# Two-layer convolution and routed-expert network on one core: order of first units, unit tables in pairs, and work moved between ScalarE and VectorE

## What was changed

Five edits that do not depend on each other; what is computed stays the same.

1. The tables are two, `tab_ex` and `tab_ga`, with the entries of a pair next to each other. One load of eight registers takes the place of two loads of four, on TensorE and on VectorE.
2. At the start of each layer's experts TensorE runs `turn(0)`, the table load, `hidden(0)`, `hidden(1)`, `turn(1)`, `hidden(2)`, `turn(2)`.
3. `b1_low(1)` and `split_b2()` stand between `add_batch(0)` and `add_batch(1)`.
4. In `norm_tokens` VectorE normalises the last three tiles of each batch, right after it has computed the shift; ScalarE the first six. Signs 0 and 1 stand ahead of the first copy, each later one behind every second copy.
5. PReLU's first batch is cut in three pieces of 384 columns, one a group, and the transposes wait by piece. On ScalarE the first four pieces stand ahead of the first copies.

Two semaphores of constants are also joined into one (`table_const`).

The order in the diff is: tables, pieces of PReLU, ScalarE's `norm_tokens` and order, VectorE's `route`, `sort_tokens` and `norm_tokens`, TensorE's `transpose_batch`, `experts` and `norm_tokens`.

```diff
-        tab_e = sb("tab_e", [1, NU], I32)
...
+        tab_ex = sb("tab_ex", [1, 2 * NU], I32)
+        tab_ga = sb("tab_ga", [1, 2 * NU], I32)
...
-        def table_values(engine, table, u, most):
+        def table_values(engine, table, u, most, most_first):
             n = min(4, NU - u)
             _, values = nc.values_load_multi_w_load_instructions(
-                table[0:1, u:u + n], engines=[engine], min_val=0, max_val=most,
+                table[0:1, 2 * u:2 * (u + n)], engines=[engine], min_val=0, max_val=most,
...
-            return values
+            first = [nc.s_assert_within(x, 0, most_first, ...) for x in values[0::2]]
+            return first, values[1::2]
...
+        PRELU = [(u * GT * P, (u + 1) * GT * P) for u in range(GPB)] +\
+                [(n * TB * P, (n + 1) * TB * P) for n in range(1, NBATCH)]
+        def piece_of(u):
+            return u if u < GPB else GPB - 1 + u // GPB
...
-                    for j in range(TB):
+                    for j in range(TB - GT):
...
-                for b in range(B):
+                def sign(b):
                     nc.scalar.activation(signs[:, b, 1:1 + H, 1:1 + W], ..., ACT.Sign, ...)
+                sign(0)
+                sign(1)
                 for j in range(NCH):
                     sc.wait_ge(conv_ready, j + 1)
                     nc.scalar.activation(slab_b[:, j * CH:(j + 1) * CH], bank_conv[j % 2][:, 0:CH], ACT.Copy)
+                    if j % 2 == 0 and j // 2 + 2 < B:
+                        sign(j // 2 + 2)
...
-            prelu_batch(0)
-            prelu_batch(1)
+            for n in range(GPB + 1):
+                prelu_piece(n)
             copy_tokens(1, 0)
-            prelu_batch(2)
+            prelu_piece(GPB + 1)
             copy_tokens(1, 1)
-            prelu_batch(3)
+            prelu_piece(GPB + 2)
             copy_tokens(1, 2)
...
                     add_batch(0)
+                    b1_low(1)
+                    split_b2()
                     add_batch(1)
...
-                if l == 0:
-                    b1_low(1)
-                    split_b2()
                 batch_stats(l, 2)
...
-                TS(tab_e[:], unit_row[:, 1, :], float(P), None, ALU.mult)
+                TS(tab_ex[:, 0::2], unit_row[:, 1, :], float(P), None, ALU.mult)
...
+                    v.wait_ge(scale1, n + 1)
+                    for j in range(TB * (n + 1) - GT, TB * (n + 1)):
+                        ins = TS(tok_b[:, j, :], tok[:, j, 0:C], rstd[:, j:j + 1], shift[:, j:j + 1], ALU.mult, ALU.add)
+                    ins.then_inc(xn1_last, 1)
...
                 for u in range(GPB * n, GPB * n + GPB):
+                    if l == 1:
+                        pe.wait_ge(stream[1], piece_of(u) + 1)
+                        pe.wait_ge(prelu_ready, piece_of(u) + 1)
...
-                for i in range(3):
-                    turn(i)
+                turn(0)
                 pe.wait_ge(table_ready, 4 * (l + 1))
...
                 units(0)
-                for u in range(3):
-                    hidden(u)
+                hidden(0)
+                hidden(1)
+                turn(1)
+                hidden(2)
+                turn(2)
...
+                    if u % GPB == GPB - 1:
+                        pe.wait_ge(xn1_last, n + 1)
+                    else:
+                        pe.wait_ge(xn1_ready, (TB - GT) * n + (u % GPB + 1) * GT)
```

More of the change, by code:

```diff
@@ L290, in metaformer_kernel @@
         ENG = mybir.EngineType
-        def table_values(engine, table, u, most):
+        def table_values(engine, table, u, most, most_first):
             n = min(4, NU - u)
             _, values = nc.values_load_multi_w_load_instructions(
-                table[0:1, u:u + n], engines=[engine], min_val=0, max_val=most,
+                table[0:1, 2 * u:2 * (u + n)], engines=[engine], min_val=0, max_val=most,
                 skip_runtime_bounds_check_because="the table's entries are clamped to this range")
-            return values
+            first = [nc.s_assert_within(x, 0, most_first, skip_runtime_bounds_check_because=
+                                        "the table's entries are clamped to this range") for x in values[0::2]]
+            return first, values[1::2]
         BEHIND = 22
@@ L458, in class_tables @@
             def class_tables():
-                pool.memset(in_class[:], 0.0).then_inc(class_const, 1)
-                pool.wait_ge(class_const, 1)
+                pool.memset(in_class[:], 0.0).then_inc(table_const, 1)
+                pool.wait_ge(table_const, N_FOLD + 1)
                 for a in range(E - 1):
                     n = E - 1 - a
-                    pool.memset(in_class[:, a * NCLS + COL0[a]:a * NCLS + COL0[a] + n], 1.0).then_inc(class_const, 1)
+                    pool.memset(in_class[:, a * NCLS + COL0[a]:a * NCLS + COL0[a] + n], 1.0).then_inc(table_const, 1)
                     if a % 2 == 0:
@@ L468, in class_tables @@
                         first, step = (a + 1) * NCLS + COL0[a] + n - 1, NCLS - 1
-                    pool.memset(in_class[:, first:first + (n - 1) * step + 1:step], 1.0).then_inc(class_const, 1)
+                    pool.memset(in_class[:, first:first + (n - 1) * step + 1:step], 1.0).then_inc(table_const, 1)
             def fold_tables():
-                pool.memset(fold64[:], -WS_ / C).then_inc(fold_const, 1)
+                pool.memset(fold64[:], -WS_ / C).then_inc(table_const, 1)
                 pool.tensor_tensor(pick[:], ident16[0:B1K, 0:E], ident16[0:B1K, 32:32 + E], ALU.add)\
-                    .then_inc(fold_const, 1)
-                pool.wait_ge(fold_const, 2)
+                    .then_inc(table_const, 1)
+                pool.wait_ge(table_const, 2)
                 pool.affine_select(out=fold64[:], in_=fold64[:], compare_op=ALU.not_equal, fill=WS_ - WS_ / C, base=0,
-                                   pattern=[[-1, P]], channel_multiplier=1).then_inc(fold_const, 1)
-                pool.tensor_scalar(pick[:], pick[:], 1.0 / C, None, ALU.mult).then_inc(fold_const, 1)
+                                   pattern=[[-1, P]], channel_multiplier=1).then_inc(table_const, 1)
+                pool.tensor_scalar(pick[:], pick[:], 1.0 / C, None, ALU.mult).then_inc(table_const, 1)
             def pick_table():
@@ L1063, in pair_codes @@
                 v.wait_ge(consts, N_CONSTS)
-                v.wait_ge(class_const, N_CLASS)
+                v.wait_ge(table_const, N_FOLD + N_CLASS)
                 weighted = work[:, 0:E * NCLS]
@@ L1270, in norm_tokens, with prelu_piece @@
                 TT(bn2[:, 6:7], par[:, 34:35], bn2[:, 3:4], ALU.mult).then_inc(bn2_ready, 1)
-            def prelu_batch(n):
-                cols = slice(CPB * n * CH, CPB * (n + 1) * CH)
+            def prelu_piece(n):
+                cols = slice(*PRELU[n])
                 STT(out=slab_c[:, cols], in0=slab_b[:, cols], scalar=bn2[:, 2:3], in1=slab_c[:, cols],
@@ L1310, in _ @@
             v.wait_ge(bn2_ready, 1)
-            for n in range(NBATCH):
-                prelu_batch(n)
+            for n in range(len(PRELU)):
+                prelu_piece(n)
             route(1)
@@ L1448, in fold_w1 @@
                 if q == 0:
-                    pe.wait_ge(fold_const, N_FOLD)
+                    pe.wait_ge(table_const, N_FOLD)
                     pe.wait_ge(bias_ready, (1, 3)[l])
@@ L1535, in units @@
                 def units(u):
-                    for k, (e, x) in enumerate(zip(table_values(ENG.PE, tab_e, u, (E - 1) * P),
-                                                   table_values(ENG.PE, tab_x, u, (NT - 1) * 2 * P))):
+                    for k, (e, x) in enumerate(zip(*table_values(ENG.PE, tab_ex, u, (NT - 1) * 2 * P, (E - 1) * P))):
                         e_of[u + k], x_of[u + k] = e, x
-                for i in range(3):
-                    turn(i)
+                turn(0)
                 pe.wait_ge(table_ready, 4 * (l + 1))
```

28 lines of the change are left out of this document (11 added, 17 removed).

## The program it belongs to

```
x = x + conv0(_ln_c(x))                     # dilated depthwise taps, two 1x1 mixes
t = tokens(x);  t = t + ffn0(_ln_t(t))      # layer 0
x = x + conv1(_ln_c(x))                     # binary 3x3 convolution, below
t = tokens(x);  t = t + ffn1(_ln_t(t))      # layer 1

def ffn(x, gate_w, gate_b, w1, b1, w2, b2): # 8 experts, the best two of each token
    weights = softmax(x @ gate_w + gate_b); keep the top 2
    h = gelu(x @ w1[e] + b1[e]);  y = sum over kept e of weight * (h @ w2[e] + b2[e])

def conv1(x):                               # x is the residual too
    h = sign(batchnorm(x));  h = conv3x3(h, sign(w) * scale)     # 16 groups
    h = batchnorm(h) + x;    return where(h > 0, h, prelu_a * h)
```

## The kernel as it stood

| | us |
|---|---|
| median of 3 runs (lowest, highest) | 616.95 (616.83, 617.09) |
| the profiled execution, its own time | 618.7 |
| its span from first to last instruction | 616.6 |
| TensorE busy | 475.9 |
| VectorE busy | 439.8 |
| ScalarE busy | 384.5 |
| GpSimd busy | 198.4 |

### Its profile

The page is one execution under the profiler, slowest core; times in us unless marked ns, Lnnn a source line. Parts: engine busy times, 40 slices in busy tenths (PEclk is TensorE's granted clock), DMA queues, the critical chain, the costliest instruction groups (busy, mean ns, idle before and its releaser), DMA issues.

```text
span 616.6 us, 16730 instructions
## 1 busy us (share of the span) xinstructions
PE 475.9 (77%) x6007; PEld 414.4 (67%) x6007; DVE 439.8 (71%) x1163; ACT 384.5 (62%) x716; POOL 198.4 (32%) x296
## 2 busy tenths in 40 slices
PE   4997992357999999998945694810499999999964
PEld 3576670127999999998524474700399999999963
DVE  3799559994777777767587369599667777776643
ACT  1353776724787777776458734685077777777743
POOL 9200000017445774333210000000554477744430
PEclk9997996557999999999975596955599999999997
DMA  9953230221111110040410000003211111100008
GB/s 177 259 179 81 54 122 16 81 86 45 23 25 34 48 47 28 30 160 19 134 38 2 0 1 0 2 22 105 65 34 25 26 42 42 47 24 24 27 30 301
DMA packets 37665, 38.61 MB, mean 63 GB/s; under 512 B 5350, under 2 KB 28084, under 8 KB 37588
## 3 DMA queue, kind: packets, MB, share of 16 engines
q1 hardware_dynamic: 31796, 27.69, 15.7%
q0 software_dynamic: 5056, 9.76, 5.8%
q10 hardware_dynamic: 736, 0.11, 0.2%
HBM read 23.09 MB, written 12.09 MB: 57 GB/s over the span
## 4 chain that ended last, share of the span: by engine, by line
PE 61%; DVE 22%; ACT 9%; issue 4%; DMA 2%; POOL 1%; SPq 0%; DVEq 0%; POOLq 0%; ACTq 0%
PE bank L1507 9%; PE bank L1508 7%; PE bank L1509 7%; PE bank L1530 7%; PE bank L1526 7%; PE bank L1527 7%; PE bank L1583 3%; ACT slab_b L726 2%; PE bank L1430 2%; PE bank L1522 2%; DVE slab_b L1110 2%; DVE rows L1032 2%; DVE slab_c L959 2%; PE bank L1389 1%; PE bank L1461 1%
## 5 line engine op out<-in xcount | busy, mean ns | idle before, releaser
L700 ACT ACTIVATE slab_c<-bank 128x512 f32<-128x512 f32 x198 | 118.3, 597 | 104.5 <-PE bank L1509 100.6
L496 POOL DMA_INDIRECT land<-routed,inv x72 | 77.2, 1072 | 297.3 <-DVE inv L1127 241.6
L1507 PE MATMUL bank<-slab_b,w1hi 128*128 x792 | 145.9, 222 | 9.8 <-issue 3.6
L1186 DVE SCALAR_TENSOR_TENSOR slab_c<-slab_c 128x512 f16<-128x512 f32 x198 | 135.9, 686 | 16.4 <-ACT slab_c L707 10.1
L1508 PE MATMUL bank<-slab_b,w1hi 128*128 x792 | 146.0, 222 | 0.0
L1509 PE MATMUL bank<-slab_b,w1lo 128*128 x792 | 145.9, 222 | 0.0
L707 ACT ACTIVATE slab_c<-slab_c 128x512 f16<-128x512 f32 x198 | 122.9, 622 | 0.0
L502 POOL DMA_INDIRECT expert_out<-slab_a,inv x72 | 85.0, 1181 | 90.5 <-DVE slab_a L1195 89.2
L1195 DVE SCALAR_TENSOR_TENSOR slab_a<-bank,gates,slab_a 128x128 f32 x198 | 69.2, 350 | 61.0 <-PE bank L1530 59.9
L1526 PE MATMUL bank<-w2hi,slab_c 128*128 x792 | 109.7, 219 | 0.0
L1527 PE MATMUL bank<-w2lo,slab_c 128*128 x792 | 109.7, 219 | 0.0
(11 more groups left out here) (266 smaller groups left out, 788.1 us busy)
## 6 DMA issues: line engine op xcount, KB each, us to landing
routed<-rows SPq DMA_DIRECT2D x8, 612.0 KB, 3.6
slab_c<-expert_out SPq DMA_DIRECT2D x8, 576.0 KB, 6.0
slab_b<-in_x_dram SPq DMA_DIRECT2D x8, 288.0 KB, 7.0
slab_a<-in_x_dram SPq DMA_DIRECT2D x4, 576.0 KB, 8.6
slab_d<-slab_c SPq DMA_DIRECT2D x32, 72.0 KB, 2.0
slab_d<-in_L_ffn_w_dram SPq DMA_DIRECT2D x1, 2048.0 KB, 8.7
out_dram<-slab_a SPq DMA_DIRECT2D x3, 576.0 KB, 2.9
land<-routed,inv POOLq DMA_INDIRECT x72, 2.7
```

Of the source, the lines that this page charges most:

```text
L496: pool.indirect_dma_start(land[:, i % LAND, :], None, routed[l], bass.IndirectOffsetOnAxis(ap=inv[:, i:i + 1], axis=0))\
L700: nc.scalar.activation(ring_h[:, u % 3, :], bank_h[u % 4][:], ACT.Gelu, scale=1.0 / (XS * WS_))\
L1186: STT(out=ring_hlo[:, u % 3, :], in0=ring_h[:, u % 3, :], scalar=HS, in1=ring_hhi[:, u % 3, :], op0=ALU.mult, op1=ALU.subtract).then_inc(h ...
L1507: mm(hv, hi[c], xhi, start=True, stop=False)
```

## Measured

The kernel now needs 2.2% less time.

The changed kernel takes 604.05 us (median of 4 runs, 601.66 to 605.32), the one before, beside it, 616.89 (4 runs, 616.46 to 617.09): a ratio of 0.9775, 95% interval 0.9753 to 0.9798. I had forecast 600.5, with a range of 591.5 to 606.5 for 8 cases in 10 and one of 597 to 603.5 for the case that I held likeliest. The profiled execution took 603.87 us with a span of 601.8, against 618.7 and 616.6 before, so the profiles differ by 14.8 us, the medians by 12.8.

The account below looks back on a forecast made before the run. No engine bounds the whole span; TensorE bounds the expert stages, between them the chain passes between engines. Terms 2.5 + 2.3 + 2.8 + 2.1 + 1.1 + 5.6 = 16.4 us give 600.5 us, 8-in-10 range 591.5 to 606.5.

Parts of the forecast that it names:

- the case that I held likeliest: Register loads: part of a load's time is fixed, a load of eight takes 0.60 us; 600.5 us in all, chance 0.45.
- Loads, 5.6: Expert units, both layers: one load of eight for two of four saves 0.12 us at each of 48 places.
- By instruction: Rival on expert register loads: a load of eight takes 0.33 us, the gap vanishes, 14.8 saved; 591.3 us, chance 0.23.
- by register: Rival on expert register loads: a load of eight takes 0.66 us, only 3.2 saved; 603 us in all, chance 0.20.
- Bias split, 2.5: Layer 0's routing: bias instructions move into idle VectorE time, so ScalarE's root comes 2.5 us earlier, right behind `w1_high(3)`.
- `norm_tokens`, 2.3: Token normalisation: VectorE becomes the bound at 6.6 us a batch against 7.08; 2.3 us saved, bounds 1.0 and 3.8.
- Signs, 2.8: Convolution: 144 matmuls run without the stop of 1.19 us and end 2.8 us earlier, bounds 2.0 and 3.5.
- PReLU, 2.1: PReLU in pieces: first transposes start 2.5 us earlier, group 2 waits for group 0's copy; 2.1 saved, bounds 1.5 and 2.4.
- clock still at the lower level in group 2: Lower bound of the PReLU step: the transposes of group 2 run at the lower clock level, saving 1.5 us.
- First units, 1.1: Start of the experts: earlier first matmuls, partly lost to a new wait; 0.2 us in layer 0, 0.9 in layer 1.
- started earlier, the clock also rises earlier: Start of the experts: an earlier clock rise wins back half of each us at the lower level.
- the clock gives it back: Rival: pauses at expert starts and transposes delay the clock's rise, 1.7 us at two of four places; 604 us, chance 0.08.

Follow-up runs that it names:

- turns first: The changed kernel with turns 0 to 2 ahead of the single table load and the three first units behind it, as before: 601.98 us.
- the 8 profiles: Profiles of runs keeping the changed kernel's order of first units; the stretches to unit 12 in both layers add up to 79.95 to 80.83 us.
- a turn between: The changed kernel with first units ordered turn 0, load, turn 1, hidden 0, hidden 1, turn 2, hidden 2: 601.92 us.

## Review

### Why the prediction was right

The time fell inside the range of 8 in 10, 3.5 us above the forecast and 0.5 above the forecast's own range (597 to 603.5). The largest term and two others came as reasoned; three were too high. By its own steps:

- **Loads, 5.6.** Right, as the likeliest case had it. A load of eight takes 0.59 where I took 0.60, the step over it is 1.53 where I took 1.54, and over the 24 loads of layer 1 the step fell by 0.119 on average, against 0.12. Undone, the medians rise by 4.8. "By instruction" and "by register" are both excluded: 0.59 is neither 0.33 nor 0.66. The rule of the Trainium skill that the prediction weighed (page "Runtime: NRT & Kernel Launch", section "Instruction fetch mechanics": about 200 ns a register from HBM even in bulk) speaks of HBM, from which no run here loads; it doesn't carry over to these loads from SBUF, where 331 ns for four and 590 for eight make 65 a register and 71 fixed. In layer 0, though, only 1.28 of 2.5 arrived behind unit 12. Up to unit 83 it saved 2.22; from there to unit 98 the time rose by 1.06, as the clock fell behind the stop at unit 84, where in layer 1 it fell by 0.63. That stop was in the kernel before too, but in its one profile the clock stayed at the higher level. Whether the change brings the fall stays open. The prediction didn't look at this stop; the fall behind it is in 10 of the 12 profiles that have the stop, and in neither of the two without it.
- **Bias split, 2.5.** Right: 2.61, and 2.58 by its undoing.
- **`norm_tokens`, 2.3.** Right in mechanism. VectorE became the bound as said; the cycle is 6.67 where I had 6.6, so three batches gave 1.2 instead of 1.5, and the last 0.7 instead of 0.8. By its undoing the stage is 2.0.
- **Signs, 2.8.** The sum was met (2.74), and half of that was luck. I counted the rise from the second start, behind the stop ("a rise that came late"), and so credited the edit with the 8.8 us of the profile of before. With the stop back the rise came after 4.9, as soon as without it, and the edit is worth 1.3. Without a stop the rise came 2.8 to 5.5 us after the first matmul in the profiles, and the stretch took 19.4 to 20.6.
- **PReLU, 2.1.** Mis-sized: 1.48 in the profiles, 0.77 by its undoing. The start came 2.09 earlier, not 2.5 (2.15 behind the first piece, where I had 1.75): the two ScalarE operations on a piece take 0.61 and 0.71, not 0.5 to 0.6. The copy of group 0 was at 371.41, behind piece 3 as I said, but it wasn't what the transposes waited for: group 2 followed group 1 without a stop, because at the lower level TensorE itself was that slow. I let the lower level stand as a bound ("clock still at the lower level in group 2", 1.5), where it was the case.
- **First units, 1.1.** This step failed: the measured gain is about zero. The start came 0.90 earlier in layer 0, as predicted, and 1.77 in layer 1 (1.6). But the loss was taken as 0.65 a layer and was about 1.2 and 1.4: against turns first the start is 0.75 and 1.71 earlier, and unit 12 comes 0.4 later and 0.3 earlier by the average of the 8 profiles. The turn and its copy are 0.88 by themselves, within the 1 us that I had set as a limit. And "started earlier, the clock also rises earlier" did not hold in layer 1: the rise stood 5.5 us behind hidden(0), where it stood 3.7 with turns first, so the earlier matmuls were at the lower level. How the loss divides between the new wait and the clock wasn't separated; taking the wait out (a turn between) gave 2.0 us.

So the steps give, by their undoing and by stages, 2.6 + 2.0 + 1.3 + 0.8 - 0.1 + 5.6 = 12.2, against 16.4 forecast. All but the loads come to 6.6, below my bounds of 8 to 12.5 for them. The change in the medians is 12.8; the medians of the six undoings are, in the same order, 1.4, 3.8, 1.7, 0.2, -2.2 and 4.8 above the changed kernel, 9.7 in all, each with its 1 to 2 us of noise. Of the missing 4.2 us, 1.3 at PReLU is shown to be matmuls at the lower clock level; 1.5 of the signs is a late rise that I charged to the stop; 1.2 at the first units is the new wait and the lower level together; 0.3 is `norm_tokens`. My rival "the clock gives it back" had 604 us: its size came close, but I gave it 0.08, and put it down to pauses in the new order. At PReLU, where no pause was added, and in layer 1's first units, the runs show a start made earlier, out of a stage where TensorE had idled, meeting a rise that did not move with it. How the chip decides on that rise stays open.

### What to carry to other kernels

Price a sequencer load not by its own length but by what sticks out beyond the sequencer's head start: several short loads can be free where one long one is not. Where TensorE starts up out of an idle stretch, count an earlier start at the lower clock level as half its length at most, unless a trace shows the rise moving along (PReLU: 2.08 us earlier, 0.77 gained). And when steady state is tuned, look for the one block that another engine does in one piece: here twelve small instructions stood in front of a stop and, in most profiles, a fall of the clock, and spreading them gave 3.2 us back. Before a difference of a few tenths of a us is read as an edit's, compare the same stage in runs that don't touch it.

### What the runs showed of the hardware

- A load of registers from SBUF by an engine's sequencer takes 331 ns for four and 590 ns for eight on TensorE (342 and 596 on VectorE). With 0.33 us every two units no gap remains; with 0.59 us every four it is 0.14.
- A stop of 1.7 to 2.0 us in dense TensorE work was followed by 3.4 us at 1.2 GHz instead of 2.4, in 10 profiles of 12; in the two without the stop the clock stayed up.
- The same chain of convolution matmuls got the higher level after 2.8 to 5.5 us in 12 executions without a stop, and after 4.9 and 8.8 us in two with one. The stretch took 19.4 to 20.6 us without a stop, so one profile of a kernel fixes it to no better than about 1.2 us.
- Executions of the changed kernel at a mean clock of 0.89 are 2 to 4 us shorter than those at 0.87, with nothing else changed.
